# Who fetches the rows of a tile: ten of 24 tiles moved from the SP and ScalarE queues to GpSimd's indirect gather

## What was changed

`BY_ROW` has 14 tiles (13 in the middle, one in every third or fourth block from block 7 on, and the last tile) in place of 19, and eight buffers in place of six. `BY_ACT` and all its code are gone; its two buffers were the last two of the same memory. The ten tiles that are in neither list any more are gathered by POOL.

```diff
-BY_ROW = [(6 + j * 41 // 17) * TPB + ROW_TILE for j in range(18)] + [-(-E // P) - 1]
-BY_ROW_BUFS = 6
-ACT_FROM = 4
-ACT_ROWS = 1
-ACT_BLOCKS = 8
-ACT_TILE = 12
-BY_ACT = [i * TPB + ACT_TILE for i in [*range(ACT_FROM + ACT_BLOCKS, BLOCKS - 1, ACT_BLOCKS)]]
-ACT_BUFS = 2
-ACT_LOAD = 4
+BY_ROW = [(7 + j * 10 // 3) * TPB + ROW_TILE for j in range(13)] + [-(-E // P) - 1]
+BY_ROW_BUFS = 8
...
         def gathers_into(k, t):
-            return len([n for n in range(k, t + 1, TPB) if n not in BY_ROW and n not in BY_ACT])
+            return len([n for n in range(k, t + 1, TPB) if n not in BY_ROW])
...
             def gather(t):
-                if t in BY_ROW or t in BY_ACT:
+                if t in BY_ROW:
                     return
...
-            def fetch(i, k):
-                j, part = divmod(i - ACT_FROM, ACT_BLOCKS)
...
-                for p in range(first, min(first + ACT_ROWS, P)):
...
-                    act.dma_start(by_act[p:p + 1, j % ACT_BUFS].rearrange("p c d -> p (c d)").bitcast(U8),
-                                  x_bytes[:, bass.ds(at, ROW_BYTES)]).then_inc(by_act_landed[j], 16)
...
                         nc.scalar.copy(ring[:, :, bass.ds(start + 1, WIN - 1)],
                                        win_ps[bank_of(t)][:, :, 1:WIN]).then_inc(copied, 1)
-                        fetch(i, k)
...
                     if t in BY_ROW:
                         pe.wait_ge(by_row_landed[BY_ROW.index(t)], rows_in_tile(t) * 16)
-                    elif t in BY_ACT:
-                        pe.wait_ge(by_act_landed[BY_ACT.index(t)], P * 16)
```

More of the change, by code:

```diff
@@ L105 @@
 assert 8 * (STAGE_BUFS - X_BUFS) <= 2 * COLS and 2 * D <= 2 * SEG
-assert ACT_ROWS * ACT_BLOCKS * TPB >= P and P % ACT_LOAD == 0 and BY_ACT[-1] < FULL and not set(BY_ACT) & set(BY_ROW)
 assert USED > LAST * TPB + SUMS_FROM and R % W_LOAD == 0 and FREE_W % W_LOAD == 0
@@ L200, in build @@
         by_row = x_out.rearrange("p h n c d -> p (h n) c d")
-        by_act = by_row[:, BY_ROW_BUFS:BY_ROW_BUFS + ACT_BUFS]
-        act_src = sb("act_src", [len(BY_ACT), P], I32)
-        act_at = sb("act_at", [len(BY_ACT), P], I32)
         by_row_src = sb("by_row_src", [len(BY_ROW), P], I32)
@@ L291, in build @@
         by_row_ready = sem("by_row_ready")
-        act_src_loaded = sem("act_src_loaded")
-        act_ready = sem("act_ready")
-        by_act_landed = [sem(f"by_act_landed{j}") for j in range(len(BY_ACT))]
         by_row_landed = [sem(f"by_row_landed{j}") for j in range(len(BY_ROW))]
@@ L352, in gathers_through @@
         def gathers_through(t):
-            return t + 1 - len([n for n in BY_ROW + BY_ACT if n <= t])
+            return t + 1 - len([n for n in BY_ROW if n <= t])
         def group_of(t):
@@ L455, in _ @@
                 sp.dma_start(t[0:REST, FULL:FULL + 1], rest).then_inc(edges_loaded, 16)
-            sp.dma_start(act_src[:], src_by_tile[BY_ACT[0]:BY_ACT[-1] + 1:ACT_BLOCKS * TPB, :]).then_inc(act_src_loaded, 16)
             def stage_load(n):
@@ L646, in _ @@
             regs = [act.alloc_register(f"act_pos{k}") for k in range(TPB)]
-            index = []
-            def fetch(i, k):
-                j, part = divmod(i - ACT_FROM, ACT_BLOCKS)
[L652 to L661, removed]
-                for p in range(first, min(first + ACT_ROWS, P)):
[L663 to L668, removed]
-                    act.dma_start(by_act[p:p + 1, j % ACT_BUFS].rearrange("p c d -> p (c d)").bitcast(U8),
-                                  x_bytes[:, bass.ds(at, ROW_BYTES)]).then_inc(by_act_landed[j], 16)
             def step(i, tiles, sums, late, fin):
@@ L1049, in in_order @@
                         stage_low_part(STAGED_FIRST + t // 2)
-                dve.wait_ge(act_src_loaded, 16)
-                nc.vector.tensor_scalar(act_at[:], act_src[:], float(ROW_BYTES), None, ALU.mult).then_inc(act_ready, 1)
                 dve.wait_ge(by_row_src_loaded, len(BY_ROW) * 16)
@@ L1142, in tile @@
                     of = by_row[:, BY_ROW.index(t) % BY_ROW_BUFS]
-                elif t in BY_ACT:
-                    of = by_act[:, BY_ACT.index(t) % ACT_BUFS]
                 else:
```

## What the kernel has to compute

```python
seg = edge_dst * r + edge_type
S = segment_sum(h[edge_src], seg, num_segments=n * r).reshape(n, r, d)
cnt = segment_sum(ones(edge_src.shape), seg, num_segments=n * r).reshape(n, r)
agg = einsum('nrd,rdf->nf', S, relation_weights) + cnt @ rFeatures
h = relu(agg * norm + (agg * norm) @ loop_weight)      # norm = deg ** -0.5
x = layernorm(x + h)
```

## Baseline

| | |
|---|---|
| time, median of 3 runs | 1054.24 us (1053.92 to 1054.31) |
| time of the profiled execution | 1052.23 us |
| its span | 1050.4 us |
| PE busy (matmul) | 949.8 us, 90% |
| POOL busy | 775.6 us, 74% |
| VectorE busy | 738.2 us, 70% |
| ScalarE busy | 529.2 us, 50% |
| gathers of POOL into `rows` (L572) | 756, 953 ns each |
| row fetches of SP (L526) and of ScalarE (L669) | 2314 and 640, 1 KB each |
| start of their last fetch | 983.8 us and 919.9 us |
| granted clock of TensorE | 0.988 |

### Its profile

How to read it: one execution, slowest core, us unless ns; L and a number is a source line. 1 busy time by engine, 2 the same in 40 slices (tenths; PEclk the granted TensorE clock), 3 DMA queues, 4 the chain that set the end, 5 groups by cost and what they waited for, 6 DMA issues and landing times.

```text
span 1050.4 us, 31507 instructions
## 1 busy us (share of the span) xinstructions
PE 949.8 (90%) x6713; PEld 850.6 (81%) x6713; DVE 738.2 (70%) x2573; ACT 529.2 (50%) x1119; POOL 775.6 (74%) x822
## 2 busy tenths in 40 slices
PE   3489999999999989999998999999899999999997
PEld 1379988888888888888888888888888888888887
DVE  7687777766767676777677676767676776677663
ACT  3556555455545545555454555455555544554552
POOL 7777777777777777777777777777777777777770
PEclk9789999999999999999999999999999999999999
DMA  8833334444444434444444444444444344344430
GB/s 273 292 102 106 114 109 118 118 115 115 118 118 113 118 115 117 115 118 117 115 115 118 117 116 117 116 118 115 117 117 115 114 119 118 115 118 112 116 112 26
DMA packets 71124, 127.58 MB, mean 121 GB/s; under 512 B 18417, under 2 KB 44002, under 8 KB 70930
## 3 DMA queue, kind: packets, MB, share of 16 engines
q0 software_dynamic: 37920, 102.48, 34.3%
q1 hardware_dynamic: 17698, 16.04, 4.9%
q10 hardware_dynamic: 15312, 7.01, 2.3%
HBM read 115.86 MB, written 9.60 MB: 119 GB/s over the span
## 4 chain that ended last, share of the span: by engine, by line
PE 49%; DMA 23%; POOL 14%; issue 8%; POOLq 0%; DVE 0%; ACT 0%; DVEq 0%
PE win_ps L1148 25%; DMA rows<-x_parts,src 23%; PE agg_ps L1160 21%; POOL rows L572 14%; PE win_ps L1186 1%; PE win_ps L1233 1%; PE win_ps L1130 1%; PE win_ps L1185 0%; POOLq L571 0%; POOLq L134 0%; DVE ring L964 0%; PE win_ps L1237 0%; DVE ring L1028 0%; DVE h_sb L935 0%; DVE y_sb L939 0%
## 5 line engine op out<-in xcount | busy, mean ns | idle before, releaser
L572 POOL DMA_INDIRECT rows<-x_parts,src x756 | 720.1, 953 | 232.4 <-issue 168.6
L692 ACT COPY ring<-win_ps 128x451 f32 x831 | 465.8, 560 | 396.2 <-PE win_ps L1148 192.8
L1148 PE MATMUL win_ps<-hot,rows 128*128 128x480 f32 x1614 | 555.7, 430 | 58.6 <-DMA rows<-x_parts,src 53.3
L1160 PEld LDWEIGHTS agg_ps<-ring,w 128*128 128x128 f32 x3936 | 553.2, 191 | 41.9 <-DVE ring L964 0.4
L1160 PE MATMUL agg_ps<-ring,w 128*128 128x128 f32 x3936 | 561.5, 275 | 0.0
L1028 DVE TENSOR_TENSOR ring<-ring,win_ps 128x41 f32 x831 | 188.9, 227 | 289.6 <-DMA rows<-x_parts,src 195.8
L896 DVE TENSOR_SCALAR hot<-iota,key_f 128x480 fp32r<-128x480 f16 x831 | 387.5, 467 | 1.0 <-issue 1.0
L1148 PEld LDWEIGHTS win_ps<-hot,rows 128*128 128x128 f32 x1614 | 247.9, 193 | 89.4 <-DMA rows<-x_parts,src 80.4
L1130 PEld LDWEIGHTS win_ps<-hot_node,hot_type 128*128 128x128 bf16 x831 | 77.8, 100 | 43.2 <-issue 15.7
L1130 PE MATMUL win_ps<-hot_node,hot_type 128*128 128x12 bf16 x831 | 86.0, 171 | 21.9 <-DVE ring L1028 13.2
L579 POOL DMA_INDIRECT raw<-x,src x51 | 53.7, 1053 | 15.6 <-issue 14.9
(11 more groups left out here) (94 smaller groups left out, 259.3 us busy)
## 6 DMA issues: line engine op xcount, KB each, us to landing
x_out<-x_parts SPq DMA_DIRECT2D x2314, 1.0 KB
rows<-x_parts,src POOLq DMA_INDIRECT x756
x_out<-x_parts ACTq DMA_DIRECT2D x640, 1.0 KB
x_parts<-x_out SPq DMA_DIRECT2D x6, 512.0 KB, 6.7
x_parts<-ring SPq DMA_DIRECT2D x6, 512.0 KB, 6.9
out<-out_sb ACTq DMA_DIRECT2D x48, 64.0 KB
x_blk<-x ACTq DMA_DIRECT2D x47, 64.0 KB
w<-relation_w SPq DMA_DIRECT2D x8, 320.0 KB
```

The costliest lines, as they stand in the source:

```text
L572: pool.indirect_dma_start(rows[0:n, k].rearrange("p c d -> p (c d)").bitcast(F32), None, x_parts, bass.IndirectOffsetOnAxis(ap=src[0:n, t: ...
L692: nc.scalar.copy(ring[:, :, bass.ds(start + 1, WIN - 1)], win_ps[bank_of(t)][:, :, 1:WIN]).then_inc(copied, 1)
L1148: ins = nc.tensor.matmul(banks[bank_of(t)][:, 0:R * WIN], of[:, part], hot[:, t % HOTS], start=False, stop=(part == PARTS - 1), skip_group ...
L1160: ins = nc.tensor.matmul(sums_of(c), w[:, r, :], ring[:, r, bass.ds(seg, BLOCK)], start=(r == 0), stop=(r == COLS - 1))
```

## On the chip

Run time went up by 0.94%.

| | before | changed |
|---|---|---|
| median time | 1054.03 us | 1063.96 us |
| time of the profiled execution | 1052.23 us | 1061.66 us |
| its span | 1050.4 us | 1059.8 us |

The changed kernel is slower: the ratio is 1.0094, with an interval of 1.0081 to 1.0107, and the medians differ by 9.93 us. Measured a second time, in other rounds, they differed by 10.31 us (1062.34 against 1052.03 us; ratio 1.0096, interval 1.0080 to 1.0111).

A forecast was written before the change was run, and what follows sets the result against it. The prediction took POOL's issuing of indirect gathers, one each 1.25 us, to bound the kernel. Ten more gathers added 12.5 us to 1054.2 us, with nothing given back: 1066.7 us, range 1064.3 to 1068.6 us.

The forecast's parts named there:

- ten more gathers in a stream of POOL that never pauses: POOL's indirect gathers: 756 become 766, each one more step of 1.25 us, so POOL ends 12.5 us later.
- POOL's gaps put down to PE are no waits for slots: Between POOL's gathers: the 0.3 us gap is part of a gather's cost; no wait for a free slot of `rows`.
- strongest way to end not slower: At POOL: 53.4 us of gaps are true slot waits, ten gathers fit in, about 1054 us; chance of same 0.03.
- What is removed is off the path.: ScalarE and SP: each loses 640 small issues, ScalarE is half idle, PE waits on gathers; no time gained.
- Fewer small transfers won't quicken POOL.: POOL's gathers: starts stay 1.25 us apart, as near 1001 us, where neither SP nor ScalarE fetches rows.
- The sum.: Whole kernel: 1054.2 us plus 12.5 us for ten added gathers gives 1066.7 us.
- tail: PE's work after the gather landing from 1010.84 us on: all added tiles come before, so it moves as a whole.
- PE will wait some 12 us more in total.: PE, waiting on landed gathers: it can't absorb POOL's later end and merely waits some 12 us more in total.

## Review

### Why the prediction missed, and what it had right

**Main cause of the slowdown: ten more gathers in a stream of POOL that never pauses.** Right. The kernel became 9.93 us slower because POOL, which gathers rows without a pause from its first gather into `rows` to its last, made 766 gathers instead of 756; the stream grew from 949.42 to 960.12 us. The prediction said that POOL's indirect gathers, one each 1.25 us (0.95 us of work and 0.30 us between two), bind the kernel, and that ten more cost 10 x 1.25 = 12.5 us. Ten gathers put on top of the kernel before, with every row fetch left in place, made it 11.59 us slower; ten further tiles handed to POOL in the changed kernel made POOL's stream 12.19 us longer. With 104.5 us of PE's work left out the span didn't fall (1060.5 against 1059.8 us). The Trainium skill, in "DMA: Bandwidth & Descriptors", section "SWDGE vs HWDGE vs iDMA", says that GpSimd builds the descriptors of its own DMAs in software, while those of SP and ScalarE are made by hardware. The trace agrees as far as it goes: a gather of 128 rows holds POOL for 0.946 us in the median. SP needs 0.225 us for each single row that it issues, so 28.8 us for 128 rows, but on an engine that has the time; how descriptors are made no trace here shows.

**POOL's gaps put down to PE are no waits for slots.** Right. The prediction's strongest way to end not slower was that the 53.4 us of gaps before gathers which the profile puts down to PE are true waits for free slots of `rows`. They are as long as the others, 0.3 us, and with PE's work cut by 104.5 us they shrank only from 68.6 to 46.3 us in total while the gaps labelled "issue" grew from 164.9 to 188.1 us: the same gaps under another name. The exception is the first gather into `rows`, which did wait: 2.20 us in the kernel before, and 1.1 us with PE's work cut.

**"What is removed is off the path."** This step failed: it put at nothing what the removed code had cost in the setup. The prediction looked only at the 1280 removed issues of the steady part (640 of ScalarE, 640 of SP), and there it was nearly right. Its rows on POOL's waits began at 160 us and so didn't show the start. It overlooked that the row-fetched tiles also cost the setup the loads of their indices. Six of these loads are gone; `pos` is loaded 1.35 us earlier, PE ends the staging (the splitting of `x` in two) 1.52 us earlier, and POOL, which had stood 2.20 us at its first gather into `rows`, starts it 1.78 us earlier. With the six loads and VectorE's extra product put back into the changed kernel, the first gather moved back by 1.52 us and the wait was 2.08 us again; the kernel took 10.95 us over the kernel before in place of 9.93 and 10.31 us, a difference that is within the scatter. With 24 loads added to the changed kernel, the first gather came 5.45 us later and the kernel took 5.29 us longer: what moves that gather moves the end.

**"Fewer small transfers won't quicken POOL."** Right for the median gather, 946 ns before and after, but not for the few that take longer. What POOL's stream took above its number of steps x 1.25 us was, in single executions, 5.67 and 5.04 us with 24 fetched tiles, 3.76 to 4.42 us with 14, and 3.56 us with four. So 0.6 to 1.9 us came from there. That the row fetches stretch these gathers is argued from this order and not shown: two kernels with the same 24 fetched tiles differ by 0.63 us themselves, and no run took the fetches alone away.

**The sum.** 12.5 us were forecast. In the two traces it is 12.5 - 1.8 (fewer stretched gathers) - 1.8 (earlier start) + 0.5 (tail) = 9.4 us, and 9.93 us were measured: 1063.96 us, just below the lower bound of the range, 1064.3 us. A second execution of the changed kernel had the same two terms (-1.9 and -2.0 us), but a tail longer by 2.8 us, told of in the last section. The range had allowed for scatter around 12.5 us but for no term that takes time back.

**"PE will wait some 12 us more in total."** Too much. Its waits on landed rows grew by 3.9 us only, from 53.3 to 57.2 us, and the busy time of its matmuls by 6.7 us. VectorE's idle time before its add into the ring grew as well, by 9.9 us, from 289.6 to 299.5 us; the part put down to landed rows rose from 195.8 to 224.0 us, but mostly because the part put down to ScalarE fell from 81.3 to 65.5 us. By the source that add waits until POOL has issued a gather at least five tiles ahead, so it is a place where VectorE can come to wait for POOL; the profile doesn't separate that wait from the others.

### What to carry to other kernels

When one engine issues an unbroken stream of equal steps, the price of a change is the number of steps it adds times the step, and no engine with a higher busy share can take it up; look at the longest wait between steps, not at the total or at its label, and over the whole span. Then also check the start of that stream: whatever is deleted with a feature (index loads, conversions, flags) may lie in the setup, where the same stream waited once, and a wait of 2 us that occurs once is easily lost beside some 62 us of harmless gaps in the same line (63.8 us in total here). Find it by the column "longest".

### What the runs showed of the hardware that was not expected

The granted clock of TensorE can fall for a few microseconds deep in a dense run. In the second run of the changed kernel the part behind the last gather took 29.9 us, not 27.5 us. The table by stretch (us, then busy time of PE, its weight loads, VectorE, ScalarE and POOL, granted clock, DMA share, GB/s), of that run:

```profile
1018.00:1024.00 6.00, 4.40 (x33) 3.82 (x31) 3.83 (x14) 2.46 (x5) 4.62 (x5) 1.00 0.44 119
1024.00:1028.00 4.00, 3.82 (x16) 3.56 (x17) 2.42 (x8) 1.24 (x3) 2.94 (x4) 0.57 0.35 107
```

Of the first run:

```profile
1018.00:1024.00 6.00, 4.93 (x36) 4.40 (x35) 4.15 (x14) 2.80 (x5) 4.47 (x6) 1.00 0.40 115
1024.00:1028.00 4.00, 4.00 (x34) 3.80 (x33) 2.23 (x9) 1.91 (x5) 3.09 (x4) 1.00 0.39 112
```

In the four microseconds at 0.57, so mostly at the level of 1.2 GHz and the rest at 2.4 GHz, PE did 16 matmuls instead of 34. Just before, it had been idle for 1.71 us, waiting for a gather that took 4.73 us to land; in the first run the same gather took 3.73 us, PE was idle for 0.90 us, and the clock stayed at 1.00. The Trainium skill, in "TensorE: Matmul & The Clock Gate", section "What's actually happening", says that the slow level is the default and that activity releases it; a fall right behind a wait agrees with this. Of the 2.34 us by which the part behind POOL's last gather was longer, 0.97 us were there when PE started on those late rows (1024.18 against 1023.55 us, with the last gather at 1031.92 against 1032.26 us), and 1.37 us came after it, with the slow stretch; so the end moved by both. This execution was the longest of its four (1063.62 us against 1061.63 to 1062.36 us), which makes this a likely cause of scatter between executions of the same kernel.

Earlier in the run such a fall needn't cost anything. With half of the window products left out, PE waited 158.1 us on landed rows instead of 57.2, and the clock fell in eight places between 192 and 780 us; one of them is a stretch at 0.58 right behind an idle time of 1.73 us:

```profile
320.00:324.00 4.00, 3.35 (x14) 0.58 0.36 104
```

(The busy time is that of PE alone here.) POOL's stream took 960.66 us all the same, as PE could catch up while POOL set the pace.
